# Reordering the work of four engines inside a state-space mixer tile

## What was changed

Five things are done. The decay rows land in a buffer of their own (`ER`), issued a tile ahead, and the exponential reads that buffer and writes `E`. The exponentials of the second head are issued in two halves around the second tap. On ScalarE the copy of the output weights moves behind the first gate's sigmoid. On TensorE the chunk states move ahead of the first gate. On VectorE the scaling of the hidden rows moves ahead of the taps and the scores, and the low half of the gate weights is made at the start of the tile that uses it instead of at the end of the tile before; on GpSimd the scaling for the states moves ahead of the gating. The order of loads on the queue follows.

```diff
+        ER, _ = put("decay_rows", [P, NB, NCH - 1, P], F32)
@@ sync, decay_rows
-                    sp.dma_start(E[h * HP:(h + 1) * HP, :, 1:NCH].rearrange("p b c i -> p b (c i)"),
+                    sp.dma_start(ER[h * HP:(h + 1) * HP].rearrange("p b c i -> p b (c i)"),
@@ sync, tile
+                if first:
+
+                    sp.wait_ge(t_full["X"][0], BASE["X"][0] + 3 * t + 1)
+                else:
+                    sp.wait_ge(wo_hi, t)
+                apart(sp)
+                out_rows(t, s)
                 if not last:
                     for h in range(2):
                         sp.wait_ge(dif_ok, 2 * t + h + 1)
                         apart(sp)
                         cs_rows(t + 1, h)
...
+                    sp.wait_ge(wtg_lo, t + 1)
+                    apart(sp)
+                    rows(sp, raw_g, t + 1, rawg_in)
+                    sp.wait_ge(e_ok, t + 1)
+                    apart(sp)
+                    decay_rows(t + 1)
+                    sp.wait_ge(wth_lo, t + 3)
+                    apart(sp)
+                    rows(sp, raw_h, HID0 + t + 3, rawh_in)
@@ tensor, tile
-                gate(0)
                 chunk_states(0)
                 chunk_states(1)
+                gate(0)
                 gate(1)
@@ scalar, tile
                 def decay_in():
 
                     act.wait_ge(e_in, 32 * (t + 1))
-                    act.activation(E[:, :, 1:NCH], E[:, :, 1:NCH], ACT.Exp).then_inc(e_ok, 1)
+                    act.wait_ge(y_step, Y0 + 4 * t - 3)
+                    apart(act)
+                    act.activation(E[:, :, 1:NCH], ER[:], ACT.Exp).then_inc(e_ok, 1)
...
-                decay_exp(0)
+                decay_exp(0, 0)
+                decay_exp(0, 1)
                 tap_next(0)
-                decay_exp(1)
+                decay_exp(1, 0)
                 tap_next(1)
+                decay_exp(1, 1)
                 decay_in()
...
                 act.wait_ge(y_step, Y0 + 4 * t - 2)
                 gate(0)
+                act.wait_ge(rawo_in, 16 * (t + 1))
+                apart(act)
+                act.activation(WOh[:, bass.ds(s, 1), :].rearrange("p a t -> p (a t)"),
+                               WOr[:, bass.ds(s, 1), :].rearrange("p a t -> p (a t)"), ACT.Copy,
+                               scale=gw[:, bass.ds(t, 1)]).then_inc(wo_hi, 1)
@@ vector, tile
-                dve.wait_ge(cb_ok, 2 * (g + 1))
-                score(0)
-                conv_next(0)
+                lo(raw_g, WTg, wtg_hi, t + 1, wtg_lo)
                 by_head = lambda a: a.rearrange("p c (h q) -> p c h q", h=2)
...
+                conv_next(0)
+                dve.wait_ge(cb_ok, 2 * (g + 1))
+                score(0)
                 conv_next(1)
                 score(1)
...
-                if not last:
-                    lo(raw_g, WTg, wtg_hi, t + 2, wtg_lo)
@@ gpsimd, tile
                     state_part(pool, t - 1, s - 1)
-                    gated(pool, t - 1, s - 1, False)
...
                                        ALU.mult).then_inc(xd_ok, 1)
+                if not first:
+                    gated(pool, t - 1, s - 1, False)
```

More of the change, by code:

```diff
@@ L356, in _ @@
             rows(sp, raw_h, HID0 + 1, rawh_in)
-            sp.wait_ge(wtg_lo, 1)
-            rows(sp, raw_g, 1, rawg_in)
             sp.wait_ge(cs_ok, 1)
@@ L370, in _ @@
             cs_rows(0, 1)
+            decay_rows(0)
             sp.dma_start(EL[:].rearrange("p b c h -> p (b c h)"),
@@ L404, in tail @@
                     sp.wait_ge(t_full["X"][1], BASE["X"][1] + PT["X"][1] * TILES)
+                    sp.wait_ge(e_ok, TILES)
                     load_mixture(sp, 1)
@@ L801, in tap_next, with decay_exp @@
                         tap(hidT[:, b * S:(b + 1) * S], psP[:, b], t + 1, True).then_inc(tap_ok, 1)
-                def decay_exp(h):
+                def decay_exp(h, b):
                     act.wait_ge(dif_ok, 2 * t + h + 1)
                     apart(act)
[L807 to L812, removed]
+                    for c in range(NCH):
+                        k = b * NCH + c
+                        last_i = act.activation(LM[:, h, b, c], LM[:, h, b, c], ACT.Exp,
+                                                bias=nct[:, k, bass.ds(2 * t + h, 1)])
+                    last_i.then_inc(exp_ok, 1)
                 def decay_in():
                     act.wait_ge(e_in, 32 * (t + 1))
-                    act.activation(E[:, :, 1:NCH], E[:, :, 1:NCH], ACT.Exp).then_inc(e_ok, 1)
+                    act.wait_ge(y_step, Y0 + 4 * t - 3)
+                    apart(act)
+                    act.activation(E[:, :, 1:NCH], ER[:], ACT.Exp).then_inc(e_ok, 1)
                 gk = 0 if last else 1
@@ L852, in tile @@
                 gate(0)
+                act.wait_ge(rawo_in, 16 * (t + 1))
[3 more added lines that the diff above has]
+                               scale=gw[:, bass.ds(t, 1)]).then_inc(wo_hi, 1)
+                if end or last:
+                    share_hi(g, 0, 0, last)
                 gate(1)
@@ L1047, in _ @@
             lo(raw_h, WTh, wth_hi, 1, wth_lo)
-            lo(raw_g, WTg, wtg_hi, 1, wtg_lo)
             normed(1, 1)
```

## The computation

```python
proj = einsum('bsd,od->bso', h, in_proj_w)          # gate, hBC, dt
hBC = silu(causal_conv(hBC, conv_w, conv_b))        # 4 taps; hid (8192), B, C
dt = softplus(dt + dt_bias); A = -exp(A_log)
hc = hid * dt                                       # chunks of 128 tokens, 128 heads of 64
A_cs = cumsum(A * dt)                               # within a chunk
L = exp(segsum(A * dt))                             # causal decay, 128 x 128 for each head and chunk
Y_diag = (C B^T * L) @ hc
states = B^T (exp(A_cs[-1] - A_cs) * hc)            # then passed on from chunk to chunk
Y_off = (C @ prev_states) * exp(A_cs)
y = (Y_diag + Y_off + Dp * hid) * silu(gate)
out = rmsnorm_in_groups(y) * gnorm_w @ out_proj_w.T
```

## Baseline

| | before |
|---|---|
| time, median of 3 runs (range) | 1812.46 us (1812.15 to 1812.51) |
| time of the profiled execution, its span | 1807.8 us, 1806.0 us |
| TensorE matmul, busy | 1644.1 us (91%) |
| VectorE, busy | 1315.1 us (73%) |
| ScalarE, busy | 1094.2 us (61%) |
| GpSimd, busy | 851.3 us (47%) |
| granted TensorE clock, mean | 0.986 |
| taps on VectorE, one (L1020) | 747 ns x384 |
| score product on VectorE, one (L1133) | 683 ns x256 |
| exponential of a 128x128 block on ScalarE (L810) | 389 ns x1024 |
| decay rows from DRAM, issue to landing (L336) | 6.4 us x128 |

### One profiled run, no edit

One profiled execution on the slowest core, in us unless ns is written; L12 is line 12 of the kernel. 1 busy time (PEld: TensorE's weight loads), 2 busy tenths in 40 slices (PEclk: granted clock), 3 DMA queues, 4 the chain that ended last, 5 costly groups with the idle time before them and its releaser, 6 DMA issues.

```text
span 1806.0 us, 35764 instructions
## 1 busy us (share of the span) xinstructions
PE 1644.1 (91%) x9728; PEld 1353.6 (75%) x9728; DVE 1315.1 (73%) x2301; ACT 1094.2 (61%) x2138; POOL 851.3 (47%) x557
## 2 busy tenths in 40 slices
PE   4788889989999889998999889999999998999898
PEld 3677778777788778777787777877787777877776
DVE  7767784788748876687847887487865889478765
ACT  2567752778447772577627775378735785277732
POOL 1336651466506663266614665057632676146630
PEclk9789999999999999999999999999999999999999
DMA  2044521244213440244312542134402343124411
GB/s 100 24 135 110 130 69 44 74 130 105 55 50 111 129 106 25 79 106 110 99 44 67 131 107 58 50 99 127 120 23 80 106 124 85 44 87 117 105 33 47
DMA packets 72681, 155.58 MB, mean 86 GB/s; under 512 B 9392, under 2 KB 25904, under 8 KB 72624
## 3 DMA queue, kind: packets, MB, share of 16 engines
q1 hardware_dynamic: 72624, 155.01, 31.7%
HBM read 152.36 MB, written 2.62 MB: 86 GB/s over the span
## 4 chain that ended last, share of the span: by engine, by line
PE 38%; DMA 15%; ACT 15%; issue 11%; DVE 11%; SPq 7%; ACTq 2%; POOL 1%; DVEq 0%; POOLq 0%
PE psD L604 15%; DMA wo_raw<-in_out_proj_t 14%; PE psP L438 13%; SPq L336 3%; DVE wt_gate L949 3%; DVE hidT L1020 3%; ACT L847 3%; ACT hidT L847 3%; PE psD L574 3%; SPq L330 2%; PE psX L551 2%; PE psX L581 2%; ACT silu_gate L823 2%; ACT wo_hi L839 2%; ACT wt_gate L678 1%
## 5 line engine op out<-in xcount | busy, mean ns | idle before, releaser
L438 PE MATMUL psP<-hT_hi,wt_gate 128*128 128x512 f32 x1024 | 354.7, 408 | 80.5 <-DVE hidT L1020 78.7
L438 PE MATMUL psP<-hT_hi,wt_hid 128*128 128x512 f32 x1024 | 351.7, 405 | 22.5 <-ACT silu_gate L823 19.8
L1340 POOL TENSOR_TENSOR hid_dt_decay<-hid_dt,decay_tok 128x384 f32<-128x384 f32 x128 | 104.0, 834 | 488.6 <-DVE hid_dt L1145 445.0
L604 PE MATMUL psD<-wo_hi,yg_split 128*128 128x512 f32 x1024 | 324.2, 392 | 9.0 <-DVE yg_split L1117 6.8
L810 ACT ACTIVATE scores<-scores,neg_cs_tok 128x128 f32<-128x128 f32 x1024 | 312.8, 389 | 0.8
L1020 DVE SCALAR_TENSOR_TENSOR hidT<-psP,conv_w,hidT 128x511 f32<-128x511 f32 (+2 forms) x384 | 286.8, 747 | 34.0 <-ACT hidT L668 5.8
L438 PEld LDWEIGHTS psP<-hT_hi,wt_gate 128*128 128x128 f32 x1024 | 195.3, 191 | 145.8 <-DVE hidT L1020 104.7
L1133 DVE TENSOR_TENSOR scores<-scores,psR 128x512 f32<-128x512 f32 x256 | 168.9, 683 | 114.3 <-ACT scores L810 99.7
L1317 POOL TENSOR_SCALAR_AFFINE_SELECT scores<-cs_rows 128x1024 f32<-128x1024 f32 x128 | 140.1, 1118 | 230.7 <-PE psD L574 181.2
L438 PEld LDWEIGHTS psP<-hT_hi,wt_hid 128*128 128x128 f32 x1024 | 192.7, 188 | 66.7 <-ACT silu_gate L823 25.5
L604 PEld LDWEIGHTS psD<-wo_hi,yg_split 128*128 128x128 f32 x1024 | 192.2, 188 | 53.3 <-DVE yg_split L1117 6.8
(11 more groups left out here) (156 smaller groups left out, 2890.0 us busy)
## 6 DMA issues: line engine op xcount, KB each, us to landing
cs_rows<-running_sums SPq DMA_DIRECT2D x128, 512.0 KB, 6.1
decay_in<-running_sums SPq DMA_DIRECT2D x128, 192.0 KB, 6.4
raw_hid<-in_in_proj_t SPq DMA_DIRECT2D x66, 256.0 KB, 2.6
raw_gate<-in_in_proj_t SPq DMA_DIRECT2D x65, 256.0 KB, 2.6
wo_raw<-in_out_proj_t SPq DMA_DIRECT2D x64, 256.0 KB, 6.2
residual<-in_x SPq DMA_DIRECT2D x2, 1024.0 KB, 6.6
raw_b<-in_in_proj_t SPq DMA_DIRECT2D x8, 256.0 KB, 3.0
raw_c<-in_in_proj_t SPq DMA_DIRECT2D x8, 256.0 KB, 3.3
```

The source lines that it names most:

```text
L438: last = pe.matmul(dst, w, h[:, a, cols], start=(n == 0), stop=(n == 3 * KD - 1))
L604: mm = pe.matmul(psD[:, m % 2], y, w[:, kt], start=(hf == 0 and n == 0), stop=(hf == 1 and n == 11))
```

## Measured

Change in run time: -5.6%.

The changed kernel takes 1710.12 us (median of 4 runs, 1707.54 to 1711.56) where the kernel before took 1812.31 us beside it (1810.2 to 1812.51). The ratio is 0.9437, 95% interval 0.9421 to 0.9453: 102 us, or 5.6%, faster.

The account below looks back on a forecast made before the run. TensorE was taken as busiest, 17.4 us of work a tile, VectorE close behind at 17.6; 17.9 us a tile, 1.15 less in 64 tiles, saves 74 us from 1812: 1738 us, between 1705 and 1778.

Parts of the forecast that it names:

- the wait for the rows: On ScalarE: its wait for the decay rows, 234.4 us in 57 tiles, goes, so sigmoid work and the next tile's exponentials start earlier.
- ScalarE's first tap of the convolution: In a hidden tile: estimated to come about 1.2 us earlier against TensorE's start.
- TensorE's 1.49 us pause ahead of the first gate: TensorE's wait for VectorE's first-half taps, 78.7 us over 63 tiles; the state matmuls, 1.5 us a tile, fill it.
- the size of the tile after the change: Each of 64 hidden tiles was to take 17.9 us, 1.15 us less: 74 us in all.
- TensorE's own work: With the pauses gone, TensorE's work was put at some 17.4 us a tile.
- VectorE's sum: VectorE's work, about 17.6 us a tile with the gate weights' low half stretched beside GpSimd, close behind TensorE's.
- the last tile of a group: Nothing was added for the last tiles, though their longer pause could return a few us more.
- The 19.05 us that it started from: TensorE's steady tile before: projections start at 601.45 and the next tile's at 620.50.
- The split exponential: On ScalarE: the half exponential was to move the second tap from 609.09 to about 608.
- The score product that now stands ahead of VectorE's second taps: VectorE's new order was to leave part of the pause at the second gate's start still paid.
- The way to slower: State matmuls ahead of both gates end these about 2.6 us later a tile; a third makes 1870 us; slower 0.05.
- GpSimd's product for the states: At 610.38 before, could be ready near 608; the slower case had it still ending near 612.0.

## Review

### Why the prediction was right, and where it fell short

The forecast was faster by 74 us, 1738 us, in a range from 1705 to 1778; measured were 102 us and 1710.12. Direction and range held. The size was short, and in one of the causes a part was not seen.

**The main cause is ScalarE's lateness from loads that land late.** The decay rows were issued right behind 1 MB of other loads on one queue and landed 6.4 us after issue (median), and ScalarE stood 234.4 us in all for them. Everything behind that wait ran late into the next tile. The queue in turn waited for weights that this late work prepares, so the lateness was handed on from tile to tile. Measured from the end of one tile's off-diagonal matmuls to the end of the next tile's, the first distance of a group was always 17.74 to 17.80 us and later ones went over 20. With the rows a tile ahead and nothing else changed, the kernel took 1748.23 us against 1806.11, and nearly every tile took 17.75 us. The output weights, which had stood behind the rows on the queue, came about 3.3 us sooner in that kernel as well, so the share of either load alone stays open. The prediction named the wait for the rows, and estimated ScalarE's first tap of the convolution 1.2 us earlier against TensorE; in the tile it read, the tap started 4.74 us after the end of the tile before, and 3.72 in the changed kernel, 1.02 us earlier (3.71 already with the rows ahead alone). That step was right. It was not seen that the lateness is handed on over a group.

**The second cause is the pause that the state matmuls now fill.** The prediction took TensorE's 1.49 us pause ahead of the first gate as one thing. It was two: 0.82 us that stay where ScalarE is on time, and the rest that ScalarE's lateness brought. Filling the fixed part is worth 0.66 us a tile (17.75 to 17.09). Putting the first gate back ahead of the state matmuls in the changed kernel gave 1745.68 us, with the 0.82 us pause and a 17.75 us tile. The two causes do not simply add: with the new orders of TensorE, VectorE and GpSimd alone and the rows late, the ratio to before was only 0.9951, as TensorE then waited for the gate's sigmoid instead. In order, the sum of the 56 distances within groups fell by 59.9 us with the rows ahead, by another 4.0 us with everything else of the change except the states ahead of the first gate, and by 31.9 us with that as well: 95.8 us, of 98.9 us of span.

**The step that failed is the size of the tile after the change, 17.9 us.** It measured 17.09, and 17.11 in the mean of the 56 distances (957.9 / 56). Four terms were off:

- TensorE's own work was put at 17.4 us; the whole tile takes 17.09 with a pause of 0.16 in it. The rows of the tile that was read already gave less: 19.05 without its two pauses of 1.49 and 0.39 us is 17.17.
- VectorE's sum was put at 17.6 us and called close behind, with the low half of the gate weights stretched to 2.31 us beside GpSimd. In the tile that was read VectorE was busy for 16.26 of 18.78 us (601.34 to 620.12), in the steady tile of the changed kernel for 14.35 of 17.09 (571.62 to 588.71). The subtraction takes 0.85 us in the mean there (1.24 before), and VectorE waits 1.84 us a tile for TensorE. Its taps lie on the chain, but its sum is not a second limit.
- Nothing was added for the last tile of a group. Its distance was 18.30 to 21.94 us in the first seven groups of before, 19.74 in the mean, and is 17.27 after: 2.5 us each, of which 1.15 had been counted. In three of the seven, those of 20.34 us and more, TensorE's granted clock also fell (below).
- The 19.05 us that it started from run from one hidden projection to the next of a single tile. By the ends of the off-diagonal matmuls that tile took 18.78 us, and the mean is 18.82 (1053.7 / 56). Against the mean, 17.9 would have made 0.92 us a tile and 59 us in 64 tiles. That the forecast of 74 us came nearer to the 102 is luck in this part.

**The split exponential did not do what was said.** ScalarE's second tap was to come about 1.1 us earlier through it. It did come 1.15 us earlier, 6.60 us after the end of the tile before instead of 7.75, but in the kernel with only the rows ahead, which keeps the exponentials whole, it already started at 6.72. That leaves 0.12 us for the split, and ScalarE then waits 0.95 us for TensorE's second hidden projection. The score product that now stands ahead of VectorE's second taps, from which the prediction expected part of a pause to remain, leaves TensorE only 0.16 us ahead of the second gate.

**The way to slower did not open.** The state matmuls now stand ahead of both gates and could have held them up. That needed GpSimd's product for the states to end as late as before, 10.7 us after the previous tile's end. It ends 5.9 us after it (577.51 on a tile start of 571.62), 0.4 us before TensorE asks for it.

What the split exponentials, the later copy of the output weights, the moved low half and the orders of VectorE and GpSimd are worth by themselves was not measured. With the rows ahead and the first gate still ahead of the states they shortened the 56 distances by 4.0 us together; the orders of VectorE and GpSimd are also what has the states ready in time, so part of the 31.9 us is theirs.

### What to carry to other kernels

Compare the distance from tile to tile over a whole loop before pricing one tile: where the first of every group is the same and the later ones are longer and vary, look for an engine whose lateness is handed on, and for the wait that starts it. A load that an engine needs in the middle of its order should not stand right behind large loads on the queue; here a place well behind them, in a buffer that is free a tile early, removed the wait. Filling a pause on the busiest engine can pay little while another engine is late: here 5 to 9 us alone, 35 to 41 us after the rows were put ahead.

### What the runs showed of the hardware

A subtraction on VectorE with two inputs in SBUF took 0.68 us alone (median of 63 low halves of the hidden weights in the kernel before), and up to 2.9 us when GpSimd had begun an instruction first: the low halves of the weights of B and C had medians of 2.34 and 2.87 us in the kernel before. One low half of the gate weights started at 621.49 us beside a GpSimd addition that ran from 621.14 to 622.98, and ended at 623.53, 0.55 us after it. In these rows the one that begins first goes undelayed. In the changed kernel a low half of the weights of B began at 641.23 us, ahead of a GpSimd addition that began at 641.44; it and the one of C right behind it took 0.68 us each, and the addition 2.78 us. In the kernel before the same addition had begun first (680.46) and took 2.17 us, and the low half behind it (680.84) 2.33. The Trainium skill, "SBUF — State Buffer", section "SBUF: two separate sides", says that VectorE with two SBUF inputs and a GpSimd instruction that reads SBUF share a port pair by an exclusive lock, held for the whole instruction of whoever starts first; the trace agrees, as the one that began second was the longer one in either order.

A pause can cost more than itself. In the last tile of one group of before, TensorE paused 1.79 us ahead of the gate, after work at full clock, and the granted clock then fell (windows of the kernel before: the stretch, its length, then the busy time of PE, PEld, DVE, ACT and POOL, the granted clock, DMA share and GB/s):

```profile
663.00:668.00 5.00, 3.21 (x15) 2.31 (x14) 3.75 (x6) 4.48 (x13) 2.14 (x1) 1.00 0.91 252
668.00:672.00 4.00, 4.00 (x12) 3.10 (x11) 3.93 (x7) 0.92 (x2) 3.57 (x4) 0.58 0.60 126
672.00:676.00 4.00, 4.00 (x25) 3.43 (x23) 2.11 (x10) 3.97 (x7) 2.28 (x1) 0.99 0.00 0
```

The mean of 0.58 from 668 to 672 us is mostly the lower of the two levels, 1.2 GHz. Seven matmuls from 668.63 to 671.60 came 0.42 us apart, where ten from 663.10 to 665.41 came 0.23 us apart: about 1.4 us more in all. The Trainium skill, "TensorE: Matmul & The Clock Gate", section "Part 1: The HAM clock gate (the "warmup" mystery)", tells of a gate that passes half or all of the clock pulses by how busy the engine has been; that the lower level followed a pause agrees. The pause alone does not decide: of the six pauses of 1.79 to 1.87 us ahead of a gate in the kernel before, four were followed by a granted clock of 0.62 or 0.63 in the mean of the next 4.5 us, and two, of 1.82 and 1.84 us, by 1.00. After its pauses there of 1.1 to 1.6 us it stayed at 1.00. In the changed kernel it was 1.00 in the mean from 100 to 1680 us, against 0.99 in the kernel before from 100 to 1750.
